# Four graph layers on one core: three operands of VectorE moved to PSUM, the score scale moved into the query weights, the gathers written out

### Which function is being tuned?

```python
# layer 0: attention over edges (D = 64, 4 heads of 16)
scores = einsum('ehd,ehd->eh', q[dst], k[src]) / sqrt(16)
alpha  = scatter_softmax(scores, dst)              # segment max, exp, segment sum
x = layernorm(x + segment_sum(alpha * v[src], dst) @ Wo)
# layer 1: gated by an edge MLP
msgs = mlp(x)[src] * mlp(edge_attr_32)
x = layernorm(x + layernorm(x + segment_sum(msgs, dst)))
# layer 2: attention with edge features
w = exp(clip((k[src] * q[dst] / sqrt(16) * E).sum(-1), -5, 5))
x = layernorm(x + segment_sum(v[src] * w, dst) / (segment_sum(w, dst) + 1e-6))
# layer 3: two sums over neighbours, each followed by a matmul
y = relu((segment_sum(x[src], dst) + x) @ W1 + b1)
x = layernorm(x + (segment_sum(y[src], dst) + y) @ W2 + b2)
```

### Which lines change?

Scale: ScalarE multiplies the query columns of layer 0's projection weights by 1/4 once, and the copy that scaled each group's transposed scores into `score_t` in SBUF is gone; its readers take the scores from PSUM. Scan: the forward scan writes its result to PSUM and the backward one reads it there. Weights: in passes 1 and 3 VectorE first copies a group's message weights (128 by 32) to PSUM and the product that forms the messages reads them there. Gathers: no loop, no copy of indexes (each indirect DMA reads its column of `src_idx` directly), and no gather for the four tiles past the last edge; the waits of the last group count fewer rows.

```diff
 # gather, on GpSimd
-            nc.gpsimd.tensor_copy(index[:, 0, :], src_idx[:, 0:GROUP]).then_inc(C["index"], 1)
-            body(0, 0, 0, True, False)
-            body(1, 0, 1, True, False)
-            with pool.Fori(0, (GROUPS - 2) // INDEXES - 1) as i:
-                ...
+            for g in range(GROUPS):
+                u = g % 2
+                if g >= 2:
+                    for s, n in users:
+                        ...
                 for k in range(GROUP):
-                    pool.indirect_dma_start(gathered_rows(u, width)[:, k, :], None, table,
-                                            bass.IndirectOffsetOnAxis(index[:, m, k:k + 1], 0)
-                                            ).then_inc(C["gathered"][u], 16)
+                    t = g * GROUP + k
+                    if t < TILES:
+                        pool.indirect_dma_start(gathered_rows(u, width)[:, k, :], None, table,
+                                                bass.IndirectOffsetOnAxis(src_idx[:, t:t + 1], 0)
+                                                ).then_inc(C["gathered"][u], 16)
 # ScalarE in mix
-            def scores(g, u):
-                ...
-                nc.scalar.mul(score_t[:, u, :], banks(7)[0:H * GROUP, u * P:(u + 1) * P], DH ** -0.5
-                              ).then_inc(A0["score_t"], 1)
 # VectorE in mix and attend
-        def weighted(u, values):
+        def weighted(dve, C, g, u, values):
+            factors = banks(6 if C is A0 else 7)[:, 3 * P:3 * P + GROUP * H].rearrange("p (k h) -> p k h", h=H)
+            nc.vector.tensor_copy(factors, message[:, u, :, D:A]).then_inc(C["factors"], 1)
+            dve.wait_ge(C["factors"], g + 1)
             return nc.vector.tensor_tensor(heads(message[:, u, :, 0:D]), heads(values),
-                                           message[:, u, :, D:A].unsqueeze(3).to_broadcast([P, GROUP, H, DH]), ALU.mult)
+                                           factors.unsqueeze(3).to_broadcast([P, GROUP, H, DH]), ALU.mult)
 # the scans of mix
-                of, to = score_t[:, u, :], running[:, u, :]
-                nc.vector.tensor_tensor_scan(to, cuts_in[:, u, 0:P], of, -BIG, ALU.add, ALU.max).then_inc(A0["scan"], 1)
+                of, to = banks(7)[0:H * GROUP, u * P:(u + 1) * P], running[:, u, :]
+                forward = banks(6)[0:H * GROUP, 2 * P:3 * P]
+                nc.vector.tensor_tensor_scan(forward, cuts_in[:, u, 0:P], of, -BIG, ALU.add, ALU.max).then_inc(A0["scan"], 1)
                 dve.wait_ge(A0["scan"], 2 * g + 1)
-                nc.vector.tensor_tensor_scan(to[:, ::-1], cuts_in[:, u, 1:P + 1][:, ::-1], to[:, ::-1], -BIG, ALU.add, ALU.max
+                nc.vector.tensor_tensor_scan(to[:, ::-1], cuts_in[:, u, 1:P + 1][:, ::-1], forward[:, ::-1], -BIG, ALU.add, ALU.max
                                              ).then_inc(A0["scan"], 1)
 # ScalarE, once, before layer 0's projections
+            nc.scalar.mul(w_qkv[:, 2 * D:], w_qkv[:, 2 * D:], DH ** -0.5).then_inc(q_scaled, 1)
```

More of the change, by code:

```diff
@@ L27 @@
 CHUNK = 4
-INDEXES = 4
 BIG = 1.0e30
@@ L55, in build_gnn @@
     PAIRS = GROUPS // 2
-    assert (GROUPS - 2) % INDEXES == 0
     EG = GROUP * P
@@ L143, in build_gnn @@
         gain = sb("gain", [P, 1])
-        index = sb("index", [P, INDEXES, GROUP], i32)
         work = sb("work", [P, 2 * GROUP * 4 * D])
@@ L153, in build_gnn @@
         score = sb("score", [P, 2, H * GROUP])
-        score_t = sb("score_t", [H * GROUP, 2, P])
         edge_in = sb("edge_in", [P, 2, GROUP, D])
@@ L201, in build_gnn @@
         w_scaled = sem("w_scaled")
+        q_scaled = sem("q_scaled")
         variance = sem("variance")
@@ L215, in build_gnn @@
         O3 = sems("out3", "staged acc_ps added")
-        A0 = sems("mix", "index onehot onehot_ps onehot_t expanded product score score_ps score_t scan shifted "
+        A0 = sems("mix", "onehot onehot_ps onehot_t expanded product score score_ps scan shifted factors "
                          "exp weights_ps weights kept coded message reduced ends added")
@@ L220, in build_gnn @@
         A0["cuts"] = [sem(f"mix_cuts{u}") for u in range(2)]
-        B0 = sems("gated", "index onehot edge_ps edge_t hid_ps hid edge_mm message reduced added")
+        B0 = sems("gated", "onehot edge_ps edge_t hid_ps hid edge_mm message reduced added")
         B0["gathered"], B0["edge"] = gathers("gated"), [sem(f"gated_edge{u}") for u in range(2)]
-        C0 = sems("attend", "index onehot onehot_ps onehot_t expanded edge_ps edge_t edge_mm chain weights "
+        C0 = sems("attend", "factors onehot onehot_ps onehot_t expanded edge_ps edge_t edge_mm chain weights "
                             "message reduced added")
@@ L226, in build_gnn @@
         C0["edge"] = [sem(f"attend_edge{u}") for u in range(2)]
-        G0 = sems("gin_a", "index onehot reduced added")
+        G0 = sems("gin_a", "onehot reduced added")
         G0["gathered"] = gathers("gin_a")
-        G1 = sems("gin_b", "index onehot reduced added")
+        G1 = sems("gin_b", "onehot reduced added")
         G1["gathered"] = gathers("gin_b")
@@ L464, in gather, with rows_landed @@
         def gather(pool, C, table, width, users):
-            def body(g, pair, m, first, last):
-                u = m % 2
-                if not first:
+            for g in range(GROUPS):
+                u = g % 2
+                if g >= 2:
                     for s, n in users:
                         if isinstance(s, list):
-                            pool.wait_ge(s[u], n * pair)
+                            pool.wait_ge(s[u], n * (g // 2))
                         else:
                             pool.wait_ge(s, n * (g - 1))
[L475 to L478, removed]
                 for k in range(GROUP):
-                    pool.indirect_dma_start(gathered_rows(u, width)[:, k, :], None, table,
-                                            bass.IndirectOffsetOnAxis(index[:, m, k:k + 1], 0)
-                                            ).then_inc(C["gathered"][u], 16)
-            nc.gpsimd.tensor_copy(index[:, 0, :], src_idx[:, 0:GROUP]).then_inc(C["index"], 1)
-            body(0, 0, 0, True, False)
-            body(1, 0, 1, True, False)
-            with pool.Fori(0, (GROUPS - 2) // INDEXES - 1) as i:
[L488 to L492, removed]
+                    t = g * GROUP + k
[3 more added lines that the diff above has]
+                                                ).then_inc(C["gathered"][u], 16)
+        def rows_landed(g, i):
+            return landed(i) if not (isinstance(g, int) and g == LAST) else 16 * (GROUP * (i + 1) - (GROUPS * GROUP - TILES))
         def landed(i):
@@ L551, in keep @@
             def keep(g, u, i):
-                act.wait_ge(A0["gathered"][u], landed(i))
+                act.wait_ge(A0["gathered"][u], rows_landed(g, i))
                 if since(g, 2):
@@ L555, in keep @@
                 nc.scalar.copy(kept[:, u, :, :], rows[:, u, :, D:2 * D]).then_inc(A0["kept"], 1)
-            def scores(g, u):
-                act.wait_ge(A0["score_ps"], g + 1)
-                if since(g, 2):
-                    act.wait_ge(A0["shifted"], g - 1)
-                nc.scalar.mul(score_t[:, u, :], banks(7)[0:H * GROUP, u * P:(u + 1) * P], DH ** -0.5
-                              ).then_inc(A0["score_t"], 1)
             def body(i):
@@ L571, in body @@
                     keep(g, u, i)
-                    scores(g, u)
             onehots(0, 0)
@@ L782, in turn_weights @@
                 pe.wait_ge(A0["exp"], g + 1)
-                pe.wait_ge(A0["score_t"], g + 1)
                 turned(banks(7)[:, (8 + u) * 32:(9 + u) * 32], exp_t[:, u, :], ident[0:H * GROUP, 0:H * GROUP]
@@ L991, in body @@
                     pe.wait_ge(G["onehot"], g + 1)
-                    pe.wait_ge(G["gathered"][u], landed(i))
+                    pe.wait_ge(G["gathered"][u], rows_landed(g, i))
                     if since(g, 2):
@@ L1110, in scan @@
             def scan(g, u, i):
-                dve.wait_ge(A0["score_t"], g + 1)
+                dve.wait_ge(A0["score_ps"], g + 1)
                 dve.wait_ge(A0["cuts"][u], 16 * (i + 1))
@@ L1137, in messages @@
                 dve.wait_ge(A0["kept"], g + 1)
-                weighted(u, kept[:, u, :, :]).then_inc(A0["message"], 1)
+                weighted(dve, A0, g, u, kept[:, u, :, :]).then_inc(A0["message"], 1)
             def body(i):
@@ L1143, in body @@
                     dve.wait_ge(A0["expanded"], g + 1)
-                    dve.wait_ge(A0["gathered"][u], landed(i))
+                    dve.wait_ge(A0["gathered"][u], rows_landed(g, i))
                     if since(g, 2):
@@ L1212, in body @@
                     dve.wait_ge(B0["edge_mm"], g + 1)
-                    dve.wait_ge(B0["gathered"][u], landed(i))
+                    dve.wait_ge(B0["gathered"][u], rows_landed(g, i))
                     nc.vector.tensor_tensor(message[:, u, :, 0:D], gathered_rows(u, D),
@@ L1229, in body @@
```

(5 more changed lines are left out.)

### Where does the old version spend its time?

The page is one execution under the profiler, slowest core; times in us unless marked ns, Lnnn a source line. Parts: engine busy times, 40 slices in busy tenths (PEclk is TensorE's granted clock), DMA queues, the critical chain, the costliest instruction groups (busy, mean ns, idle before and its releaser), DMA issues.

```text
span 11207.9 us, 147202 instructions
## 1 busy us (share of the span) xinstructions
PE 6520.0 (58%) x34946; PEld 5617.7 (50%) x34946; DVE 4900.2 (44%) x12636; ACT 1275.8 (11%) x2530; POOL 8041.2 (72%) x9159
## 2 busy tenths in 40 slices
PE   6777777757777777577777774333333343333333
PEld 5667667635555555466666664333333333333332
DVE  4666666643333333455555554232323223232323
ACT  2222222211111111111111111000000000000000
POOL 5777777717777777377777775777777757777775
PEclk6776776758888888688888886655656555655656
DMA  4333333302222222144444442111111111111111
GB/s 103 76 77 76 76 77 76 76 15 40 39 38 39 38 38 39 36 103 101 101 101 102 101 101 54 26 26 26 26 26 26 26 24 26 26 26 26 26 26 25
DMA packets 1232772, 591.03 MB, mean 53 GB/s; under 512 B 1075409, under 2 KB 1102371, under 8 KB 1232612
## 3 DMA queue, kind: packets, MB, share of 16 engines
q0 software_dynamic: 260224, 372.07, 15.7%
q1 hardware_dynamic: 972516, 218.61, 9.3%
HBM read 569.81 MB, written 24.00 MB: 53 GB/s over the span
## 4 chain that ended last, share of the span: by engine, by line
POOL 45%; issue 24%; PE 13%; DMA 9%; DVE 5%; ACT 2%; DVEq 1%; POOLq 1%; SPq 0%; ACTq 0%
POOL work L480 43%; PE psum L751 8%; DMA work<-kv_table,index 4%; DMA work<-x_table,index 2%; DMA work<-y_table,index 2%; PE psum L725 1%; POOL index L477 1%; ACT big L555 1%; PE psum L718 1%; PE psum L978 1%; PE psum L695 1%; DVE onehot L1077 1%; DVE big L1119 1%; PE psum L838 1%; DVE big L1117 0%
## 5 line engine op out<-in xcount | busy, mean ns | idle before, releaser
L480 POOL DMA_INDIRECT work<-kv_table,index x3232 | 3160.1, 978 | 978.0 <-issue 920.5
L751 PE MATMUL psum<-onehot,work 128*64 128x128 f32 x6464 | 1459.7, 419 | 2665.8 <-DMA work<-y_table,index 1329.1
L751 PEld LDWEIGHTS psum<-onehot,work 128*64 128x64 f32 x6464 | 1313.0, 225 | 2812.3 <-issue 2809.8
L1095 DVE TENSOR_TENSOR acc<-acc,psum 64x128 f32 (+1 forms) x4040 | 1131.8, 280 | 2889.1 <-PE psum L751 2831.5
L480 POOL DMA_INDIRECT work<-xt_table,index x1616 | 1529.3, 946 | 487.5 <-issue 485.5
L480 POOL DMA_INDIRECT work<-y_table,index x1616 | 1529.2, 946 | 487.6 <-issue 454.6
L480 POOL DMA_INDIRECT work<-x_table,index x1616 | 1529.3, 946 | 487.2 <-issue 451.8
L1077 DVE TENSOR_TENSOR onehot<-psum,dst_rel 128x1024 f32<-128x1024 f32 x1010 | 1226.9, 1215 | 145.8 <-issue 77.2
L725 PE MATMUL psum<-work,onehot_t 128*128 128x64 f32 x6464 | 1100.6, 343 | 161.5 <-ACT onehot_t L658 146.1
L725 PEld LDWEIGHTS psum<-work,onehot_t 128*128 128x128 f32 x6464 | 1073.3, 259 | 220.9 <-issue 218.7
L1095 DVE TENSOR_TENSOR big<-big,psum 64x128 f32 (+1 forms) x4040 | 1133.0, 280 | 12.4 <-DVE acc L1095 0.6
(11 more groups left out here) (199 smaller groups left out, 5694.9 us busy)
## 6 DMA issues: line engine op xcount, KB each, us to landing
work<-q_table SPq DMA_DIRECT2D x3232, 32.0 KB
work<-kv_table,index POOLq DMA_INDIRECT x3232
edge_in<-in_edge_attr_dram SPq DMA_DIRECT2D x201, 256.0 KB
work<-xt_table,index POOLq DMA_INDIRECT x1616
work<-x_table,index POOLq DMA_INDIRECT x1616, 2.4
work<-y_table,index POOLq DMA_INDIRECT x1616, 2.4
edge_in<-in_edge_attr_dram SPq DMA_DIRECT2D x201, 128.0 KB
kv_table<-big SPq DMA_DIRECT2D x26, 256.0 KB, 2.2
```

The source lines that it names most:

```text
L480: pool.indirect_dma_start(gathered_rows(u, width)[:, k, :], None, table, bass.IndirectOffsetOnAxis(index[:, m, k:k + 1], 0)).then_inc(C["g ...
L751: last = nc.tensor.matmul(to[0:width, k // 4, k % 4 * P:(k % 4 + 1) * P], of(k), onehot[:, u, k, :], start=True, stop=True)
L1095: nc.vector.tensor_tensor(to, to, of(k)[0:width, 0:P], ALU.add).then_inc(C["added"], 1)
```

### What were the times without the change?

| | us |
|---|---|
| median of 3 executions | 11183.81 |
| lowest, highest | 11179.36, 11183.82 |
| profiled execution, own time | 11209.79 |
| its span in the profile | 11207.9 |
| GpSimd busy, 9,159 instructions | 8041.2 (72%) |
| TensorE matmul busy | 6520.0 (58%) |
| VectorE busy | 4900.2 (44%) |
| ScalarE busy | 1275.8 (11%) |
| mean busy share of the 16 DMA engines, queue 0 and queue 1 | 15.7%, 9.3% |

### What was expected?

GpSimd, issuing indirect DMAs back to back, was taken to bound all five passes. Savings of 90 + 25 + 103 = 218 us from 11184 gave 10966, with some microseconds for instruction loading 10970 us; 8 in 10 between 10900 and 11070.

### Faster or slower?

The edit saved 1.7% of the run time.

The changed kernel took 10988.87 us (median; 10987.8 to 10990.29) against 11183.74 us, a ratio of 0.9827 with a 95% interval of 0.981 to 0.9844: 195 us less. Its profiled execution took 10990.29 us, with a span of 10988.5 us. The profiled execution of the kernel before had been 26 us above that kernel's median, so the two traces lie further apart than the times: 11207.9 - 10988.5 = 219.4 us.

What follows compares the result with a forecast made beforehand.

Steps and rivals of the forecast that it cites:

- GpSimd's issue of gathers bounds all five passes: All five passes: GpSimd issues one indirect DMA per tile back to back, 1.25 us each with the gap; consumers have slack.
- Index copies, 90 us: GpSimd, all passes: each index copy costs about 0.09 us, mostly hidden in the next gather's gap; 1,005 copies give 90 us.
- Padding, 25 us: End of each of five passes: four gathers fewer, 20 x 1.25 = 25 us.
- The hold by VectorE, 103 us: Passes 1 and 3: VectorE's two-input SBUF operations lengthen gathers, 978 against 946 ns; a PSUM input returns 3,232 x 32 ns.
- Three terms simply added: Whole kernel: index copies, padding and PSUM operands summed, 90 + 25 + 103 = 218 us off 11184 us.
- The gap of 0.30 us shrinks: Before each gather on GpSimd: the issue gap shrinks a little; reason for the range's low side, 10900 us.
- loading stalls cost time: Written-out gathers: thousands of instructions loaded once each; some microseconds allowed, and with remaining contention the range's high side, 11070 us.
- The case of a loss of 320 us: GpSimd runs dry about 2 us every 50 of 8,060 gathers, ending at 11290 us; slower by over 0.2%: chance 0.04.

### Why was the prediction right?

The forecast was 10970 us, with a range of 10900 to 11070, from a sum of 218 us: 90 for the index copies, 25 for the padding, 103 for gathers that VectorE held up. The kernel took 10989 us, 195 us less than before. The main cause is that the product which forms the messages, one of whose inputs now lies in PSUM, no longer holds up GpSimd's gathers: the PSUM operands alone gave 96 us.

**GpSimd's issue of gathers bounds all five passes: right.** Whatever lengthened or shortened GpSimd's work moved a pass by about as much. With the index copies put back the five passes grew by 76 to 84 us in sum; an unused product added in pass 4 held 31 gathers for 13 us in sum, and the pass took 14 us more. The consumers had the slack that the prediction gave them, except for one wait of 11 to 13 us near the start of pass 1, which it overlooked and which the change left.

**Index copies, 90 us: right.** With the copies put back alone the passes grew by 83.7 us against one trace of the changed kernel and by 76 against the other, 0.08 us for each of 1,005 copies. A copy is 0.20 us long, but most of it lies in the gap of 0.30 us that stands before a gather anyway.

**Padding, 25 us: right as far as was measured.** Written out and without the padding, but with the copies kept, a pass in which nothing was held fell by 5 us, which is four gathers of 1.25. The padding was not taken out by itself, so a few microseconds of this can belong to the loop.

**The hold by VectorE, 103 us: the mechanism was right and is the largest single cause.** With the PSUM operands alone the kernel took 11112.6 us beside 11208.6 us, 96 us less, and the gathers of passes 1 and 3 fell from 978 to 946 ns in the mean. With the message weights alone moved back into SBUF, passes 1 and 3 grew by 84 and 45 us. A product added in a pass where VectorE is idle, with its output unused, held a gather for up to 0.54 us when both its inputs lay in SBUF (31 of 202 products did) and never when one lay in PSUM (0 of 202). So this is the largest part of the 195 us; the index copies are the second, the padding a small third. The Trainium skill, "SBUF — State Buffer", section "SBUF: two separate sides", states it as an exclusive lock on a port pair that VectorE and GpSimd share, which a VectorE instruction with two SBUF inputs, if it starts first, holds to its end against a GpSimd instruction that reads SBUF. On the hold by VectorE the rows agree: held gathers of 1.41 and 1.48 us beside SBUF inputs, each ending 0.82 to 0.83 us after the product did, and 0.94 us beside a PSUM input.

**Three terms simply added: the sum came out, but each term holds in one order only.** In the traces the passes got 95 us shorter by the PSUM operands, 29 more by writing the gathers out without padding but with the index copies, and 84 more by dropping the index copies, together 207; the prediction had 103, 25 and 90. That order is the one in which its terms were read: the hold in a kernel that still copied indexes, the copies in pass 2, where no gather is held. In the other order they do not come out. The gathers alone gave 77 us instead of the 25 + 90 of the sum, and 77 and 96 make 173, less than the 208 that both gave when the kernel before took as long. In pass 1 the gathers alone gave nothing (2138.6 us after 2138.0), because the excess of the held gathers (what they take beyond a free one's 0.94 us, summed) rose from 67 to 88 us: without the copy, 59 gathers began just ahead of the product and were held for 0.55 us and more, where nearly all had begun 0.2 us behind it and were held for 0.29. With the copies gone, the hold is worth about 130 us and not 103. The prediction said nothing of this; it did not need it, since both were changed.

**218 against 195 us: part luck.** The traces differ by 219.4 us, close to the sum, but the sum counts the passes alone, and these gave 207. The other 12 us came off the rest of the span, of which the sum knows nothing; that rest is 796 to 801 us in the five traces without index copies and 807 to 812 in the three with them, and why was not looked into. On the other side, the trace of the kernel before came from an execution of 11210 us, which is what that kernel took at three later timings (11207 to 11211), while it took 11184 us when it was first timed. So the base of the sum was 26 us above the base of the measurement. The changed kernel took 10989 us at first and 10999 us later. Why the kernel before was faster at its first timing is open: no trace of such an execution exists, and the chip of the first timing is not on record. That its products caught fewer gathers there would fit, but was not shown.

**The gap of 0.30 us shrinks, or loading stalls cost time: neither.** The gap was 0.30 us in the written-out code as in the loop. Instruction loads on one queue rose from 21 to 81 packets and from 0.17 to 0.66 MB, and GpSimd had no more pauses than before, 14 of some 2 us in each pass. The case of a loss of 320 us rested on a pause every 50 gathers, for which no row was given, and did not come at all.

### What carries over to other kernels?

Where GpSimd issues indirect DMAs back to back, look for single gathers that are longer than the rest and for the VectorE instruction that runs when they start; if it reads two SBUF operands, move the smaller one to PSUM, since a copy of 0.17 us on an engine with spare time bought 0.3 to 0.6 us on the bounding one. Price such a hold from the gathers' mean duration, not from the product's count, because only coincidences cost; and take it as the price in that kernel, since another change to the rhythm of the gathers moves it (67 us in pass 1 with index copies, 88 without). When two changes act on the same engine's rhythm, measure them together as well as apart: here the rewritten gathers gave nothing in pass 1 by themselves and 23 us once the hold was gone (2071.3 to 2048.4).

### What did the runs show of the hardware?

A held gather ends 0.82 us after the product that held it, whether it was held for 0.1 or for 0.6 us (0.81 to 0.84 in passes 1, 3 and 4 of these traces). A free gather takes 0.94, so by these figures what it is held at lies about 0.12 us into it.

Which of the two gives way does not follow from the recorded starts alone. In pass 4 with the added product, 33 products with both inputs in SBUF began 0.00 to 0.14 us after a gather, and none of these gathers was held; the products that began in the first 0.04 us took up to 0.72 us themselves instead of 0.68. In pass 1 of the kernel with the gathers alone, 59 products began 0.00 to 0.08 us after a gather, and all 59 gathers were held and took 1.49 to 1.57 us, while the products took their usual 0.67. One of each, GpSimd and the product, first pass 4, then pass 1:
```profile
7704.15 0.95 POOL L474 DMA_INDIRECT work<-x_table,src_idx  x1 [0.30 <-issue]
7704.17 0.70 DVE L1255 TENSOR_TENSOR message<-iota 128x512 f32<-128x512 f32 x1
...
1619.72 1.57 POOL L474 DMA_INDIRECT work<-kv_table,src_idx  x1 [0.30 <-issue]
1619.80 0.67 DVE L1087 TENSOR_TENSOR message<-big,message 128x512 f32<-128x512 f32 x1
```
What tells the two passes apart is open. A product that began 0.27 us or more after a gather held nothing and was not delayed itself (0.67 to 0.68 us). The Trainium skill, "SBUF — State Buffer", section "SBUF: two separate sides", says that whichever instruction starts first has the port pair for its whole length. The hold by the product fits, as it lasts to the product's end, and so does pass 4, where a gather that started first was not held. Two things do not fit by recorded starts: in pass 1 gathers were held that had started first, and products that began in the midst of a gather's 0.94 us ran at once.

Every 112th gather was followed by a pause of 2 us instead of 0.30 (some of them 2.3 to 3.1 us, most of these in pass 3), in every pass and every kernel, loop or not. Timeline of pass 2 of the changed kernel, GpSimd:
```profile
2714.89 0.94 POOL L474 DMA_INDIRECT work<-xt_table,src_idx  x1 [0.30 <-issue]
2716.14 0.94 POOL L474 DMA_INDIRECT work<-xt_table,src_idx  x1 [0.30 <-issue]
2719.13 0.94 POOL L474 DMA_INDIRECT work<-xt_table,src_idx  x1 [2.05 <-issue]
2720.37 0.94 POOL L474 DMA_INDIRECT work<-xt_table,src_idx  x1 [0.30 <-issue]
```
That is 14 pauses in a pass and about 14 x 1.7 = 24 us. It follows the number of gathers, not the code, the table or the row width; what it is was not tried.
